# DMA transposes for the gated product's two halves, and the base of each Runge-Kutta stage made without the cubic one stage ahead

### What does this kernel compute?

```python
def derivative(q, p, drive):                      # q, p: (64, 512)
    dq = q - q ** 3 / 3 - p + drive + tanh(q) @ coupling.T + bias
    dp = 0.08 * (q + 0.7 - 0.8 * p)
    return dq, dp
# per step: dq1..dq4 at q, q + DT/2 dq1, q + DT/2 dq2, q + DT dq3
q_next = clip(q + DT / 6 * (dq1 + 2 * dq2 + 2 * dq3 + dq4), -20, 20)     # p alike
# per row xf of the 64 x 64 states
shared = silu(g) * y @ shared_dw.T                # y, g = split(xf @ shared_gw.T), 704 wide each
out += (silu(g_e) * u_e) @ down_w[e].T * w_e      # for the two chosen experts, 352 wide
result = x + shared + out
```

### Which lines change?

Two things. (1) In the scan's tiles the gated product goes to PSUM without being turned, ScalarE and VectorE split it there into two f16 halves in SBUF (two buffers by turns), and one DMA transpose on the SyncE queue turns both halves into `ht`; the "down" matmuls wait for that DMA. TensorE's transposes stay in the tail only. (2) The base of a stage was cubic, then cubic with the reference, then with p, three operations on VectorE (and a fourth in the last stage of a step). Now `given`, p with the reference, is made on VectorE in the stage ahead, after the state's combination, and the base is one subtraction of the cubic, whose constant takes in the state's own term. GpSimd's waits move to `given`. Some buffers are placed anew.

```diff
+OWN = [1.0, 0.0, 0.0, 1.0 / 3.0]
...
+            def halves_turned(pos, j):
+                n = pos.jobs(j)
+                sp.wait_ge(s["hts_rdy"], n + 1)
+                if n:
+                    sp.wait_ge(s["y_mm"], n)
+                sp.dma_start_transpose(ht[:].rearrange("p a k t -> p (a k) t"),
+                                       halves[n % 2][:].rearrange("p a h -> p (a h)")).then_inc(s["ht_in"], 16)
...
             def tile_part(pos, chain, ffn, experts, last=False):
+                if pos.tile > XTILE:
+                    halves_turned(pos, -1)
                 if ffn:
                     rows_of_state(pos)
...
+                    if ffn and i in (2, 4):
+                        halves_turned(pos, i // 2 - 1)
+                    if experts and i == 6:
+                        halves_turned(pos, 2)
...
                 if k == 2:
 
                     pool.wait_ge(s["psum1"], t + 1)
-                    pool.wait_ge(s["base_rdy"], g + 1)
+                    pool.wait_ge(s["given_rdy"], g + 1)
...
             def hidden_lead(pos, j):
-                act.wait_ge(s["ht_mm"], pos.jobs(j) + 1)
+                n = pos.jobs(j)
+                act.wait_ge(s["h_rdy"], n + 1)
+                act.activation(halves[n % 2][:, 0], padded, ACT.Copy).then_inc(s["hth_rdy"], 1)
...
-                if k == 3:
-                    dve.wait_ge(s["qsum"], 3 * t + 2)
-                    stt(q[1][:], q[3][:], 1.0 / 3.0, q[1][:], ALU.mult, ALU.add).then_inc(s["qsum"], 1)
-
                 dve.wait_ge(s["sq_rdy"], g + 1)
-                stt(cube, cube, 1.0, q[k][:], ALU.subtract, ALU.mult).then_inc(s["cubic_rdy"], 1)
+                stt(cube, cube, STEP[k] + OWN[k], q[k][:], ALU.subtract, ALU.mult).then_inc(s["cubic_rdy"], 1)
...
-                dve.wait_ge(s["cubic_rdy"], g + 1)
-                stt(cube, cube, -STEP[k], (q[1] if k == 3 else ref)[:], ALU.mult,
-                    ALU.add).then_inc(s["half_base"], 1)
                 if route_of(pos.tile):
                     routing(g_route, table[i][1])
-                p_ready(dve, pos, i)
-                dve.wait_ge(s["half_base"], g + 1)
-                stt(base[:], p[k][:], -STEP[k] / BETA, cube, ALU.mult, ALU.add).then_inc(s["base_rdy"], 1)
+                dve.wait_ge(s["cubic_rdy"], g + 1)
+                dve.wait_ge(s["given_rdy"], g + 1)
+                tt(base[:], given[:], cube, ALU.subtract).then_inc(s["base_rdy"], 1)
...
+            def given_of(pos, i):
+                k, st = i % STAGES, i // STAGES
+                t = pos.tiles(STEPS, 0, st)
+                p_ready(dve, pos, i)
+                if k == 0:
+                    dve.wait_ge(s["d_rdy"], t + 1)
+                    rest = drv[st]
+                elif k == 3:
+                    dve.wait_ge(s["qsum"], 2 * t + 2)
+                    rest = q[1]
+                else:
+                    dve.wait_ge(s["ref_rdy" if k == 1 else "ref2_rdy"], t + 1)
+                    rest = ref
+                stt(given[:], p[k][:], -STEP[k] / BETA, rest[:], ALU.mult, ALU.add).then_inc(s["given_rdy"], 1)
...
             def hidden(pos, j):
                 dve.wait_ge(s["sg_rdy"], pos.jobs(j) + 1)
-                stt(hid[:], ps_u[:, 0:H], SH / (SW * SX), hid[:], ALU.mult, ALU.mult).then_inc(s["h_rdy"], 1)
+                last = pos.tile > TILES
+                stt(hid if last else prod, ps_u[:, 0:H], SH / (SW * SX), hid if last else gate_out[pos.jobs(j) % 2],
+                    ALU.mult, ALU.mult).then_inc(s["h_rdy"], 1)
...
             def hidden_rest(pos, j):
+                n = pos.jobs(j)
+                dve.wait_ge(s["hth_rdy"], n + 1)
+                tt(halves[n % 2][:, 1], padded, halves[n % 2][:, 0], ALU.subtract).then_inc(s["hts_rdy"], 1)
...
+                    if ffn and i == 2 or experts and i == 6:
+                        hidden_rest(pos, i // 2 - 1)
                     if chain:
                         next_state(pos, i)
...
                     if chain:
                         sums(pos, i)
+                        if i < GS - 1:
+                            given_of(pos, i + 1)
+                        elif more:
+                            given_of(next_tile(pos), 0)
...
-                    if before and i == 0:
-                        hidden_rest(pos, -1)
-                    if ffn and i in (2, 4):
-                        hidden_rest(pos, i // 2 - 1)
-                    if experts and i == 6:
-                        hidden_rest(pos, 2)
+                    if ffn and i == 3 or experts and i == 7:
+                        hidden_rest(pos, i // 2)
                     if chain:
                         tanh_rest(pos, i)
...
             def up_of(pos, j, x, weights):
+                if pos.jobs(j):
+                    pe.wait_ge(s["h_rdy"], pos.jobs(j))
...
             def down_of(pos, j, weights, first=True, final=True):
-                pe.wait_ge(s["hts_rdy"], pos.jobs(j) + 1)
+                n = pos.jobs(j)
+                if n < TURNED:
+                    pe.wait_ge(s["ht_in"], 16 * (n + 1))
+                else:
+                    pe.wait_ge(s["hts_rdy"], n + 1)
...
-                        turn_of(pos, 0)
...
-                        turn_of(pos, 1)
...
-                    if experts and i == 5:
-                        turn_of(pos, 2)
...
-                        turn_of(pos, 3)
```

More of the change, by code:

```diff
@@ L137 @@
 JOB_OF += [JOBS0[TILES + 1] + x for x in range(SLOTS - XFIRST)]
+TURNED = JOBS0[TILES + 1]
+assert TURNED % 2 == 0
 class Pos:
@@ L182, in build @@
         w = arena[:, 0:(E + 2) * W16].rearrange("p (e c) -> p e c", c=W16)
-        late = [arena[:, (E + 2) * W16 + i * 2 * N:(E + 2) * W16 + (i + 1) * 2 * N] for i in range(3)]
+        late = [arena[:, (E + 2) * W16 + i * 2 * N:(E + 2) * W16 + (i + 1) * 2 * N] for i in range(4)]
         cw = sb("cw", [P, 2, NC, N], F16)
@@ L192, in build @@
         base = sb("base", [P, NC, B])
+        given = sb("given", [P, NC, B])
         vel = sb("vel", [P, NC, B])
@@ L198, in build @@
         qp = sb("qp", [P, 2, NC, P], F16)
-        hid = sb("hid", [P, H])
+        halves = [sb(f"halves{i}", [P, 2, len(HK) * P], F16) for i in range(2)]
+        gate_out = [half[:].rearrange("p a h -> p (a h)")[:, 0:2 * H].bitcast(F32) for half in halves]
+        hid = gate_out[0]
         ht = sb("ht", [P, 2, len(HK), P], F16)
@@ L203, in build @@
         x_t = [late[i].rearrange("p (c t) -> p c t", t=P) for i in range(2)]
-        y = [late[2].bitcast(F32), sb("y1", [P, N])]
+        y = [late[2 + i].bitcast(F32) for i in range(2)]
         ident = sb("ident", [P, P])
@@ L225, in build @@
         todo = sb("todo", [1, 2 * SLOTS], I32)
-        tok = [sb(f"tok{i}", [P, 1], I32) for i in range(TAGS)]
+        toks = sb("toks", [P, TAGS], I32)
+        tok = [toks[:, i:i + 1] for i in range(TAGS)]
         ws = [cols[:, 6 + i:7 + i] for i in range(TAGS)]
@@ L235, in build @@
         ps_n = pb("ps_n", [P, 512])
+        padded = ps_t[:].rearrange("p k t -> p (k t)")
+        prod = padded[:, 0:H]
         tanh_bank = pb("tanh", [P, 2, NC, B])
@@ L243, in build @@
                  "w_in0 w_in1 w_in2 w_in3 w_in4 w_hi w_lo w_scaled w_lo_pool "
-                 "tanh_rdy th_rdy tl_rdy sq_rdy rk_mm cubic_rdy base_rdy next_raw q_rdy "
-                 "v_rdy w_rdy p_rdy p0_rdy half_base ref_rdy ref2_rdy z_rdy third_rdy drv_in0 drv_in1 d_rdy "
+                 "tanh_rdy th_rdy tl_rdy sq_rdy rk_mm given_rdy cubic_rdy base_rdy next_raw q_rdy "
+                 "v_rdy w_rdy p_rdy p0_rdy ref_rdy ref2_rdy z_rdy third_rdy drv_in0 drv_in1 d_rdy "
                  "qsum psum1 psum3 psum3a psum4 qh_rdy qp_rdy "
-                 "up_mm sg_rdy h_rdy ht_mm hth_rdy hts_rdy y_mm lg_mm sc_rdy route "
+                 "up_mm sg_rdy h_rdy ht_in ht_mm hth_rdy hts_rdy y_mm lg_mm sc_rdy route "
                  "chosen_rdy rank_mm idx_rdy list_rdy list_mm todo_rdy "
@@ L319, in piece_lo @@
             eng.scalar_tensor_tensor(lo, raw, SW, hi, ALU.mult, ALU.subtract).then_inc(s["w_lo"], 1)
-        first_buf = first_buf + [qp[:].rearrange("p a b c -> p (a b c)").bitcast(F32), hid[:]]
+        first_buf = first_buf + [qp[:].rearrange("p a b c -> p (a b c)").bitcast(F32), hid]
         first_pieces = [(coupling[:, k, :], N, cw[:, 0, k, :], cw[:, 1, k, :]) for k in range(NC)]
@@ L349, in drive_in @@
                 t = pos.tiles(STEPS, 0, st + STEPS)
-                sp.wait_ge(s["qsum"], pos.tiles(3 * STEPS, 0, 3 * st + 2))
+                sp.wait_ge(s["qsum"], pos.tiles(2 * STEPS, 0, 2 * st + 2))
                 sp.dma_start(drv[st][:], drive[t]).then_inc(s[f"drv_in{st}"], 16)
@@ L367, in expert_tags_in @@
                 tag_in = s[f"tag_in{slot % TAGS}"]
-                sp.dma_start(tok[slot % TAGS][:].bitcast(F32), xs[bass.ds(row, P), N:N + 1],
+                sp.dma_start(tok[slot % TAGS].bitcast(F32), xs[bass.ds(row, P), N:N + 1],
                              allow_slow_non_contiguous=True).then_inc(tag_in, 16)
@@ L452, in _ @@
```

(52 more changed lines are left out.)

### What did one profiled run look like?

One profiled execution on the slowest core, in us unless ns is written; L12 is line 12 of the kernel. 1 busy time (PEld: TensorE's weight loads), 2 busy tenths in 40 slices (PEclk: granted clock), 3 DMA queues, 4 the chain that ended last, 5 costly groups with the idle time before them and its releaser, 6 DMA issues.

```text
span 1386.0 us, 45976 instructions
## 1 busy us (share of the span) xinstructions
PE 1230.2 (89%) x17700; PEld 879.6 (63%) x17700; DVE 1068.4 (77%) x3018; ACT 641.0 (46%) x1662; POOL 838.6 (61%) x1004
## 2 busy tenths in 40 slices
PE   3676667768999999999999999999999999989996
PEld 3555555555677676767676767677777777645553
DVE  7898898898888897889787888888888888631111
ACT  4655555554444544444444544444544454312221
POOL 5666767676666656665666675766666665542222
PEclk9898888899999999999999999999999999999999
DMA  7332324122433334343434343434344334355554
GB/s 250 128 93 93 116 88 131 36 55 55 79 79 63 79 58 94 52 90 58 86 61 94 63 92 54 94 63 89 68 78 78 72 75 64 85 154 83 86 83 62
DMA packets 172357, 117.19 MB, mean 85 GB/s; under 512 B 136112, under 2 KB 144432, under 8 KB 170864
## 3 DMA queue, kind: packets, MB, share of 16 engines
q1 hardware_dynamic: 156016, 76.16, 24.7%
q0 software_dynamic: 16128, 38.09, 13.7%
HBM read 39.95 MB, written 47.00 MB: 63 GB/s over the span
## 4 chain that ended last, share of the span: by engine, by line
PE 58%; DVE 22%; issue 6%; POOL 6%; ACT 6%; DMA 1%; SPq 0%; POOLq 0%; DVEq 0%
PE ps_g L1071 14%; PE ps_u L1071 14%; PE ps_y L1085 10%; PE ps_rk L1047 6%; PE ps_rk L1052 6%; PE ps_rk L1048 6%; POOL expert_rows L539 2%; DVE tanh L760 2%; DVE th L810 2%; DVE arena L319 2%; PE ps_t L1078 2%; DVE q L785 2%; DVE tanh L747 2%; DVE base L766 2%; ACT th L610 1%
## 5 line engine op out<-in xcount | busy, mean ns | idle before, releaser
L1047 PE MATMUL ps_rk<-th,cw 128*128 128x64 f16 x4096 | 282.3, 195 | 99.2 <-ACT th L610 87.8
L1047 PEld LDWEIGHTS ps_rk<-th,cw 128*128 128x128 f16 x4096 | 262.6, 99 | 118.3 <-ACT th L610 96.2
L1085 PE MATMUL ps_y<-arena,ht 128*128 (+3 forms) x1224 | 293.3, 385 | 1.8 <-DVE ht L953 1.6
L1048 PE MATMUL ps_rk<-th,cw 128*128 128x64 f16 x4096 | 282.0, 195 | 0.0
L1071 PE MATMUL ps_g<-arena 128*128 x864 | 261.2, 315 | 12.5 <-issue 6.3
L512 POOL TENSOR_TENSOR vel<-q,p 128x256 f32<-128x256 f32 x256 | 229.2, 895 | 60.5 <-DVE q L785 44.6
L523 POOL TENSOR_TENSOR p<-p,vel 128x256 f32<-128x256 f32 x192 | 143.7, 748 | 196.3 <-DVE base L766 119.0
L1048 PEld LDWEIGHTS ps_rk<-th,cw 128*128 128x128 f16 x4096 | 257.2, 99 | 6.4
L1071 PE MATMUL ps_u<-arena 128*128 x864 | 261.0, 315 | 0.0
L1071 PE MATMUL ps_g<-arena,qp 128*128 128x352 f16 x768 | 233.8, 317 | 0.0
L1071 PE MATMUL ps_u<-arena,qp 128*128 128x352 f16 x768 | 233.4, 317 | 0.0
(11 more groups left out here) (138 smaller groups left out, 2281.0 us busy)
## 6 DMA issues: line engine op xcount, KB each, us to landing
arena<-in_up SPq DMA_DIRECT2D x10, 1408.0 KB, 7.5
result<-res SPq DMA_DIRECT2D x33, 256.0 KB, 2.0
drv<-in_drive SPq DMA_DIRECT2D x64, 128.0 KB, 2.2
res<-in_rows SPq DMA_DIRECT2D x32, 256.0 KB, 3.7
arena<-in_down SPq DMA_DIRECT2D x20, 256.0 KB, 5.1
arena<-in_down SPq DMA_DIRECT2D x10, 192.0 KB, 6.1
arena<-expert_rows SPq DMA_TRANSPOSE x72, 4.1
tok<-expert_rows SPq DMA_DIRECT2D x72, 0.5 KB, 1.8
```

The costliest lines, as they stand in the source:

```text
L1047: mm(ps_rk[:, o], lo, th[:, 0, k], start=o == k == 0, stop=False)
L1048: mm(ps_rk[:, o], hi, th[:, 0, k], start=False, stop=False)
L1085: last = mm(ps_y[:], ht[0:hn, a, k], weights(hn, b, UP + k * N, N), start=first and k == 0 and a == b, stop=final and k == len(HK) - 1 and ...
```

### How long did it take before?

| What | Before |
|---|---|
| measured time, median of 3 | 1386.59 us |
| profiled execution's own time / its span | 1387.69 us / 1386.0 us |
| TensorE matmuls busy | 1230.2 us (89%) |
| VectorE busy | 1068.4 us (77%) |
| ScalarE busy | 641.0 us (46%) |
| GpSimd busy | 838.6 us (61%) |
| chain that ended last | TensorE 58%, VectorE 22%, issue 6%, GpSimd 6%, ScalarE 6%, DMA 1% |
| share of TensorE's transposes (line 1078) in that chain | 2% |

### What did the forecast say?

It took TensorE's queue to bound steady stages and mostly VectorE's the early ones. Sum: 1387 - 36 (transposes) - 12 (base, steady) - 12 (early tiles) + 12 (loop) = 1339; predicted 1338 us, 1308 to 1364 in 8 of 10 cases.

### What happened to the run time?

New time over old: 1.031, so slower.

The kernel after takes 1430.55 us (median of 4, 1425.34 to 1433.34) against 1386.84 us for the kernel before, run beside it: ratio 1.031, 95% interval 1.0274 to 1.0346. It is slower by 44 us, where 1338 us was forecast. The span of the profiled execution is 1427.4 us.

What follows compares the result with a forecast made beforehand.

Steps and rivals of the forecast that it cites:

- A steady stage is paid in TensorE's queue: Steady tiles, about 300 to 1200 us: TensorE, busy 194.98 of 200 us, sets the time; early stages are paid mostly in VectorE's queue.
- not 36: Steady tiles: removing TensorE's transposes, 0.38 us per group of three, four groups in each of about 24 tiles, saves 36 us.
- the loop showing through: Odd stages: with TensorE's filler shorter, the loop VectorE, ScalarE, TensorE shows through; 12 us taken off the gain.
- The sign: Fourth stage of a step: matmuls done by about 706, combination began at 707.26 behind two VectorE operations; VectorE called late.
- Takes the second's work ahead of the cubic, 12 us: Fourth stage: one VectorE operation dropped, the next one's work done earlier; 0.2 to 0.3 us in two stages per steady tile.
- the early tiles' 12 us: Early tiles: VectorE loses one operation in four stages, 16 x 0.5 to 0.9 us, a gain of about 12 us.
- They should be hidden: New DMA transposes have some 6 us before the matmuls reading them; a larger existing one lands in 3.1 us: no cost.
- The rival named ahead: Added transposes queue, landing 3 us late in one job per steady tile: 72 us, ending near 1400; slower overall 0.09.

### Why was the prediction wrong?

**The main cause.** From one state to the next the scan runs through VectorE's queue, which is worked off in order. The change puts work there ahead of operations that the loop waits for, at points where VectorE has no idle time to take it: ahead of the combination that makes the new state, and ahead of the low of the two f16 parts of its tanh, which TensorE's matmuls need. Two placements do it, each shown alone:
- The split's subtraction (0.55 us, four times a steady tile, that is, a tile after the weights are split) had to come earlier, so that a DMA could follow it. With only the split moved, its copy on ScalarE and its buffers with it, in a kernel without any transposes, the time went from 1382.70 to 1418.05 us, with some 7 of these 35 us from a lower clock, by an estimate from the tiles' lengths.
- The new operation (p with the reference) stands ahead of the low part of tanh. With only the base changed this made 1421.37 us; with the same operation behind the low part 1384.56 us, against 1388.15 us for the kernel before. Its mean length is 0.66 us in the first and 0.61 us in the second, 12 us in sum over all 256, so at least 25 of the 37 us are the place's.

**"A steady stage is paid in TensorE's queue": this step failed.** It rested on 194.98 of 200 us busy against 169.05 for VectorE. The three transposes of a job do cost TensorE about 0.33 to 0.38 us in its queue, as reckoned, but leaving them all out saved 5 us and not 36: TensorE's waits for tanh grew from 11.6 to 38.2 us in the steady tiles. The prediction had taken off 12 us for the loop showing through; about 31 were due. A TensorE that is 97% busy had just so much filler between the scan's matmuls that it came out even with the loop; less filler is more waiting. VectorE's 85% is an average over stages: from the second to the fourth stage of a step it ran almost without a gap for 9.81 us, and as long (9.83 us) when TensorE had less to do. The sign was in view: the combination of the fourth stage began at 707.26 us, 1.3 us after its matmuls, and the prediction named VectorE as late there without drawing the conclusion for the sum.

**"Takes the second's work ahead of the cubic, 12 us", and the early tiles' 12 us: the operations were counted, the places weren't.** Dropping one operation in a step is real, and the base made ahead is worth about 4 us when it is well placed. But in the early tiles the change cost 10.9 us in place of giving 12 (the base of the 65th stage is made at 336.8 us, 325.9 us before). The new operation delays the low part of tanh, for which TensorE waited 24.8 us in the first 320 us, against 9.7 us before; its other waits shrank by as much (in all 104.9 against 106.6 us). What grew is the time at 1.2 GHz, 97.6 us against 75.1 us, and the prediction had no term for the clock. With the operation moved behind, in the changed kernel, that time is 75.1 us again and that base is made at 324.9 us. Why the clock fell with no more waiting in all, the runs don't show.

**The split's moves were left out of the sum.** In the diff the subtraction, which stood ahead of low parts of tanh that VectorE had to wait for anyway, goes ahead of the state's combination in two stages, and ahead of the low part in the last stage of each step, where no time is idle. The prediction looked only at what the DMA had to hide.

**"They should be hidden": wrong, but not the main cause.** The prediction gave the DMA transposes 6 us between the halves and the matmuls, and took the landing of a larger transpose, 3.1 us, as enough. In one tile of the trace TensorE came to the first job's matmuls 3.25 us after the issue, and they could start 4.30 us after it; 30.2 us of TensorE's time in the steady tiles went on this. The rival named ahead, a landing 3 us late in one job of each tile (72 us, which on top of 1339 makes 1411 us and not the 1400 it named), thus happened at under half its size; the direction it gave was right, for another reason in the main. With the wait taken out and all else left, the time stayed: 1430.25 us for the changed kernel, and with the DMA transposes alone, the base as before, 1415.27 in place of 1413.84 us. There most steady tiles kept their length to 0.1 us without the wait, since VectorE was late behind it; three tiles with a landing up to 3.3 us late gained 8 us, and tiles in which the clock now fell lost 9 us.

**What stays open.** Each placement alone costs 35 to 37 us, both together with all else 44 us. They delay the same queue, partly between the same two points. With the split moved, taking the new operation back behind the low part gave only 16 us: all the loss of the early tiles, but 3 us of the 28.7 us that the change lost from the 65th stage to the 256th and last. Most of that thus belongs to the DMA transposes' half of the change, which alone loses 22.3 us in that stretch; how its split, its landing and the new operation share the rest was not separated. Nor was the DMA's landing tried with the split in its old places: the transposes would then start later, and their wait could become a cost of its own.

### What carries over to other kernels?

Where engines hand a loop round, ask which operations of each queue the loop waits for, what stands right in front of them, and whether the engine idles there anyway: here a part moved ahead of one of them, where nothing was idle, cost most of its length on every turn on an engine that is 85% busy, and a part moved behind was nearly free. A high busy share of an engine with filler work is no proof that it sets the pace: leaving one of its costs out, in a run of its own, gave 5 us where the busy share promised 36. A wait that the trace shows last may have another right behind it; take it away before making it the cause, and look at the clock of that run too.

### What did the runs show of the hardware?

VectorE's operation on two tensors in SBUF, 128x256 f32, takes 0.42 us alone. In the changed kernel the mean of the new operation is 0.72 us for the 204 of 256 that overlapped an elementwise operation of GpSimd and 0.42 us for the other 52. Which of the two began first matters: the kind with the drive as its other input began 0.04 to 0.05 us ahead of GpSimd's operation all 64 times and took 0.42 to 0.43 us, GpSimd's then 0.97 us on average, where its shortest are 0.71 us; the 108 that began with GpSimd's running took 0.88 us on average. With only the base changed, moving the new operation behind the low part put this kind behind GpSimd's start, and it took 0.83 us. Operations of the same size with one operand in PSUM stayed at 0.42 us beside GpSimd. The change had traded two operations with an operand in PSUM for one on two SBUF tensors and a subtraction. The Trainium skill, page "SBUF — State Buffer", section "Who interferes with whom", says that a VectorE instruction with two SBUF inputs contends with a GpSimd instruction that reads SBUF; this trace agrees, with 0.72 against 0.42 us.

The 114 added DMA transposes raised the DMA engines' share from 0.38 to 0.52 in the steady stretch, and their traffic cost nothing that these runs can tell: with no matmul waiting for them the time was 1415.27 us with them and 1418.05 us without, the ratios' intervals overlapping.

TensorE's granted clock fell with the wait for the DMA taken out. With the wait in place and the base as before the clock was 1.00 in 340 to 1180 us, with waits for the DMA of up to 3.3 us and for the high part of tanh of up to 1.1 us. Without it the waits for the high part reached 2.4 us and the mean granted clock was 0.98, that is, 27.3 us of that stretch at 1.2 GHz in place of 2.4 GHz. A tile with such a stretch took about 1 us longer than one without.
